# Reordered tables, gates and scaled results around two expert layers of a four-stage kernel

### Which function is being tuned?

```python
x = x + _L0_xattn_ref(ctx, ctx, _layernorm(x), ...)   # B=4, S=512, D=128, 16 heads, 5 sampled points
x = x + _L0_ffn_ref(_layernorm(x), ...)               # 32 experts, top 4, inner size 96
x = x + _L1_xattn_ref(_layernorm(x), ctx, ctx, ...)   # 154 keys, 16 heads
x = x + _L1_ffn_ref(_layernorm(x), ...)               # 8 experts, top 2, inner size 512

def _L0_ffn_ref(...):
    _, topk_ids = jax.lax.top_k(scores + e_bias[None, :], K)      # K = 4
    topk_w = topk_w / jnp.sum(topk_w, axis=1, keepdims=True)
    ...
    a = jax.nn.silu(g) * u * combine[:, :, None]

def _L1_ffn_ref(...):
    pi = _sinkhorn(-logits)                                       # 20 iterations
    _, top_idx = jax.lax.top_k(pi, TOP_K)                         # TOP_K = 2
    ...
    for k in range(TOP_K):
        out = out + y[top_idx[:, k], n_ar] * pi[:, k:k + 1]
```

### What does the change do?

It moves the second half's mask ahead of the first half's rows and the last keys behind the rankings; puts all 32 zero fills on SyncE and reads the first four tile positions before its other waits; opens the reads of `x0` after five key pieces instead of eight; sums the first tile table by five shifted additions; has GpSimd make `Kb2`; moves the last batch's shares into the pair loop; moves the first tail of values from pair 1 to pair 8; reorders the second tile table, with one product on ScalarE and lanes released in fours; loads four expert numbers at once; and has ScalarE scale part 1 of every batch instead of both parts of two.

```diff
--- before.py
+++ after.py
@@ -65,17 +65,19 @@
 XPAIRS, YPAIRS = 6, 3
-TAIL_PAIR = 1
+TAIL_PAIR = 8
 KV_BANKS = (7, 5)
...
 XB0, YB0 = 12, 6
+X0_KEYS = -(-XB0 * D // (NG // 2 * M))
 SHIFTED = (0, 1, 7, 13, 19)
...
 PAD_ROW = K1 * TOKENS
-SCALED_RESULTS = ((2, (0, 1)), (3, (0, 1)))
+SCALED_RESULTS = tuple((b, (1,)) for b in range(B))
+LANES_MADE = 4
 GATHERED = [16 * K0 * B] * QT + [0] * 2
@@ -485,23 +487,29 @@
+            def rows_from(i):
+                _, rows = nc.values_load_multi_w_load_instructions(tabi[0:1, 0, i:i + 4], [mybir.EngineType.SP], min_val=0, max_val=XS_ROWS - P,
+                                                                   skip_runtime_bounds_check_because=TABLE_IN_RANGE)
+                return list(rows)
+
             def load_tile(i):
-                if i % 4 == 0:
-                    _, rows4[:] = nc.values_load_multi_w_load_instructions(tabi[0:1, 0, i:i + 4], [mybir.EngineType.SP], min_val=0, max_val=XS_ROWS - P,
-                                                                              skip_runtime_bounds_check_because=TABLE_IN_RANGE)
+                if i % 4 == 0 and i:
+                    rows4[:] = rows_from(i)
                 sp.dma_start(x0[:, i % XB0, :], xs[bass.ds(rows4[i % 4], P)]).then_inc(s["tile_in%d" % (i % XB0 // 2)], 16)
             sp.wait_ge(s["tables_made"], 1)
-            for e in range(0, E0 // 2, 4):
-                _, rows = nc.values_load_multi_w_load_instructions(efilli[0:1, e:e + 4], [mybir.EngineType.SP], min_val=0, max_val=XS_ROWS - P)
+            for e in range(0, E0, 4):
+                _, rows = nc.values_load_multi_w_load_instructions(efilli[0:1, e:e + 4], [mybir.EngineType.SP], min_val=0, max_val=XS_ROWS - P,
+                                                                   skip_runtime_bounds_check_because=TABLE_IN_RANGE)
                 for row in rows:
                     sp.dma_start(xs[bass.ds(row, P)], nil[:]).then_inc(s["fill_out"], 16)
+            sp.wait_ge(s["tables_made"], 2)
+            rows4 = rows_from(0)
             sp.wait_ge(s["fill_out"], 16 * (E0 + EXPERT_LOADS))
+            sp.wait_ge(s["key_sums"], 2 * X0_KEYS)
+            sp.wait_ge(s["kbd_ready"], X0_KEYS)
             for j in range(2):
                 sp.wait_ge(s["scattered%d" % j], SCATTERED[j])
-            sp.wait_ge(s["tables_made"], 2)
-            sp.wait_ge(s["kbd_ready"], 4 * B)
-            rows4 = []
             for i in range(XB0):
@@ -644,6 +652,11 @@
                                  cx[:, b, P + 1:P + 33].unsqueeze(1).to_broadcast([D, GH, 32])).then_inc(s["tails"], 1)
+            pads = Kb2[:].rearrange("p b g (j m) -> p (b g j) m", j=GH)
+            pool.memset(pads[:, :, M - P:].bitcast(F32), 0.0).then_inc(s["zeros_made"], 1)
+            pool.wait_ge(s["key_sums"], 4 * B)
+            pool.wait_ge(s["kbd_ready"], 2 * B)
+            pool.tensor_copy(pads[:, :, 0:M - P], Kbd[:].rearrange("p b g j m -> p (b g j) m")[:, :, P:M].bitcast(F32)).then_inc(s["zeros_made"], 1)
             pool.wait_ge(s["yrows_made"], 1)
@@ -829,7 +842,7 @@
                     act.activation(rsc[:, ts], rsc[:, ts], ACT.Exp, scale=-1.0).then_inc(s["scored"], 1)
-                for i in range(3):
+                for i in range(6):
                     keys(i)
@@ -876,14 +889,9 @@
             last_post()
-            keys(3)
-            act.wait_ge(s["tables_made"], 1)
-            for e in range(E0 // 2, E0, 4):
-                _, rows = nc.values_load_multi_w_load_instructions(efilli[0:1, e:e + 4], [mybir.EngineType.Activation], min_val=0,
-                                                                   max_val=XS_ROWS - P, skip_runtime_bounds_check_because=TABLE_IN_RANGE)
-                for row in rows:
-                    act.dma_start(xs[bass.ds(row, P)], nil[:]).then_inc(s["fill_out"], 16)
-                i = (e - E0 // 2) // 4 + 4
+            for b in range(2):
+                values(b)
+            for i in (6, 7):
                 keys(i)
@@ -906,6 +914,8 @@
+            act.wait_ge(s["key_sums"], 4 * B)
+            act.wait_ge(s["kbd_ready"], 2 * B)
             high_pair(0)
@@ -1012,6 +1022,8 @@
             act.preload_act_table_set("silu_and_others")
+            act.wait_ge(s["tiles_made"], 1)
+            act.activation(tiles_of[:, :, 1, :], tiles_of[:, :, 0, :], ACT.Identity, scale=pcol[:, 0:1]).then_inc(s["tiles_made"], 1)
@@ -1249,20 +1262,23 @@
                 chosen_experts(1, HALVES[1])
+                masks(HALVES[1])
                 rows_of(0, HALVES[0])
-                masks(HALVES[1])
                 rank = rows_of(1, HALVES[1])
...
-            def last_shares():
+            def last_shares(n):
                 b = B - 1
                 w = w0all[:, b * QT:(b + 1) * QT, :]
...
@@ -1364,16 +1380,17 @@
             ntile, skip, ends = tn[:, 1, :], tn[:, 2, :], tn[:, 3, :]
-            c.tick(dve.tensor_tensor(tbelow[:, 0], irow[:, 0:E0].unsqueeze(1).to_broadcast([P, E0, E0]),
-                                     irow[:, 0:E0].unsqueeze(2).to_broadcast([P, E0, E0]), ALU.is_le))
...
-            c.link(dve.tensor_tensor(tbelow[:, 1], tbelow[:, 0], ntile.unsqueeze(1).to_broadcast([P, E0, E0]), ALU.mult))
-            c.link(dve.reduce_sum(ends, tbelow[:, 1], AX_X))
-            c.link(dve.tensor_scalar(tpast[:, 0, :], ends, pcol[:, 0:1], None, ALU.is_le))
+            c.link(dve.tensor_copy(counts[:, 16:], tni[:]))
+            c.tick(dve.tensor_copy(ntile, counts[:, 16:]))
+            c.tick(dve.tensor_scalar(skip, counts[:, 16:], -float(P), float(REGION), ALU.mult, ALU.add))
+            for n in range(5):
+                done, more = tsum[:, n % 2], tsum[:, 1 - n % 2]
+                c.link(dve.tensor_tensor(more[:, 16:], done[:, 16:], done[:, 16 - 2 ** n:16 + E0 - 2 ** n], ALU.add))
...
@@ -1389,22 +1406,17 @@
-            last_shares()
             for i in range(1, LOW_PIECES):
                 low_weights(i)
-            c.link(dve.memset(Kb2[:].bitcast(F32), 0.0))
             for i in range(2 * B):
...
                                          op0=ALU.mult, op1=ALU.add).then_inc(s["key_sums"], 1)
-                dve.wait_ge(s["key_sums"], i + 1)
+                dve.wait_ge(s["key_sums"], 2 * i + 1)
                 dve.tensor_tensor(Kbd[:, b, gs_, 0:GH // 2, 0:M], ktmp[:, i].unsqueeze(2).to_broadcast([P, 2, GH // 2, M]),
-                                  band(M, GH // 2), ALU.mult)
-                dve.tensor_tensor(Kb2[:, b, gs_, :].rearrange("p g (j m) -> p g j m", j=GH)[:, :, :, 0:M - P],
-                                  ktmp[:, i, :, P:M].unsqueeze(2).to_broadcast([P, 2, GH, M - P]), band(M - P, GH), ALU.mult)\
-                   .then_inc(s["kbd_ready"], 1)
+                                  band(M, GH // 2), ALU.mult).then_inc(s["key_sums"], 1)
@@ -1436,6 +1448,8 @@
                     dve.tensor_tensor(h0[:, m % 2], s0[:, m % 2], up, ALU.mult).then_inc(s["h0_ready"], 1)
+                if 4 <= m < 4 + 2 * 3 and m % 2 == 0:
+                    last_shares((m - 4) // 2)
                 if 16 <= m < 16 + 2 * 6 and m % 2 == 0:
@@ -1648,40 +1662,39 @@
             c.settle()
-            c.link(dve.reduce_sum(pos[:], pose[:], AX_X))
-            c.link(dve.tensor_copy(posi[:, 0, :], pos[:].rearrange("p k t -> p (k t)")))
+            with nc.allow_low_precision("sums of one whole number and zeros"):
+                c.link(dve.reduce_sum(posi[:, 0, :].rearrange("p (k t) -> p k t", k=K1), pose[:], AX_X))
             c.tick(dve.tensor_scalar(posi[:, 1, :], posi[:, 0, :], P - 1, None, ALU.bitwise_and))
...
             lane, tile = posf[:, 0, :], posf[:, 1, :]
+            wide = [P, K1 * NT, TILES]
+            dve.tensor_tensor(tiles_of[:, :, 0, :], tile.unsqueeze(2).to_broadcast(wide),
+                              irow[:, 0:TILES].unsqueeze(1).to_broadcast(wide), ALU.is_equal).then_inc(s["tiles_made"], 1)
             for n in range(K1 * NT):
                 last = dve.tensor_scalar(lane_of[:, n, :], irowb[:], lane[:, n:n + 1], None, ALU.is_equal)
-                if n % 8 == 7:
+                if n == 0:
+                    dve.wait_ge(s["tiles_made"], 1)
+                    dve.tensor_tensor(tiles_of[:, :, 2, :], tiles_of[:, :, 0, :],
+                                      irow[:, 0:K1 * NT].unsqueeze(2).to_broadcast(wide), ALU.mult).then_inc(s["tiles_made"], 1)
+                if n % LANES_MADE == LANES_MADE - 1:
                     last.then_inc(s["lanes_made"], 1)
-            wide = [P, K1 * NT, TILES]
-            c.link(dve.tensor_tensor(tiles_of[:, :, 0, :], tile.unsqueeze(2).to_broadcast(wide),
-                                     irow[:, 0:TILES].unsqueeze(1).to_broadcast(wide), ALU.is_equal))
-            dve.tensor_scalar(tiles_of[:, :, 1, :], tiles_of[:, :, 0, :], pcol[:, 0:1], None, ALU.mult).then_inc(s["tiles_made"], 1)
-            dve.tensor_tensor(tiles_of[:, :, 2, :], tiles_of[:, :, 0, :],
```

(114 more changed lines are left out.)

### What does the profiler show before the change?

One profiled execution on the slowest core, in us unless ns is written; L12 is line 12 of the kernel. 1 busy time (PEld: TensorE's weight loads), 2 busy tenths in 40 slices (PEclk: granted clock), 3 DMA queues, 4 the chain that ended last, 5 costly groups with the idle time before them and its releaser, 6 DMA issues.

```text
span 883.8 us, 13713 instructions
## 1 busy us (share of the span) xinstructions
PE 612.9 (69%) x3901; PEld 388.4 (44%) x3929; DVE 583.3 (66%) x1481; ACT 434.9 (49%) x929; POOL 413.2 (47%) x434
## 2 busy tenths in 40 slices
PE   4588888788788361999936787777742122999990
PEld 2244334334334331889803333434421111888880
DVE  2766789889897986577524657886646666444443
ACT  2396777787898254555511354535231010455552
POOL 3317437478686775000067887745200001667741
PEclk9998989999999585999955889988875555999996
DMA  5597987665783041555316111000030000111115
GB/s 166 190 296 252 309 267 257 209 218 182 237 271 118 30 138 52 139 145 152 114 48 237 27 27 43 13 0 13 1 119 0 1 0 9 46 46 49 47 32 151
DMA packets 82752, 102.82 MB, mean 116 GB/s; under 512 B 11317, under 2 KB 66169, under 8 KB 82298
## 3 DMA queue, kind: packets, MB, share of 16 engines
q1 hardware_dynamic: 58618, 80.05, 28.0%
q0 software_dynamic: 6592, 13.51, 5.2%
q10 hardware_dynamic: 17472, 8.39, 3.3%
HBM read 82.25 MB, written 19.66 MB: 115 GB/s over the span
## 4 chain that ended last, share of the span: by engine, by line
PE 38%; DVE 30%; ACT 9%; DMA 7%; POOL 6%; issue 6%; SPq 2%; ACTq 0%; DVEq 0%; POOLq 0%
DMA oh<-index 4%; PE PS L2175 4%; POOL yb L656 3%; PE PS L2153 3%; PE PS L2158 3%; DVE nmx L1477 3%; DVE oh L1327 2%; PE PS L2166 2%; PE PS L1983 2%; PE PS L2058 2%; PE PS L2056 2%; PE PS L1889 2%; PE PS L2107 1%; PE PS L1884 1%; PE PS L1933 1%
## 5 line engine op out<-in xcount | busy, mean ns | idle before, releaser
L656 POOL DMA_INDIRECT yb<-ys,yrow x64 | 61.2, 956 | 119.3 <-DMA ys<-y 97.2
L722 POOL DMA_INDIRECT xg<-xrows,tok x39 | 37.6, 964 | 107.1 <-DVE tok L1684 95.5
L1327 DVE TENSOR_SCALAR oh<-oh,pcol 128x2048 bf16<-128x2048 bf16 x80 | 68.8, 859 | 20.1 <-DMA oh<-index 19.1
L615 POOL DMA_INDIRECT xs<-xn,row x64 | 71.7, 1121 | 18.2 <-issue 13.6
L1884 PE MATMUL PS<-oh,T 128*128 128x512 bf16 x212 | 64.0, 406 | 19.6 <-ACT oh L840 16.6
L1889 PE MATMUL PS<-oh,T 128*32 128x512 bf16 x960 | 72.0, 409 | 0.5 <-issue 0.4
L839 ACT ACTIVATE oh<-oh,pcol 128x512 bf16<-128x512 bf16 x80 | 57.9, 723 | 14.9 <-DMA oh<-index 14.9
L1898 PE MATMUL PS<-ident,gs 128*128 128x128 f32 x320 | 54.9, 297 | 8.2 <-ACT vv L861 7.7
L840 ACT ACTIVATE oh<-oh,pcol 128x512 bf16<-128x512 bf16 x80 | 57.8, 722 | 2.6
L1477 DVE TENSOR_REDUCE nmx<-PS 128x4 f32<-128x616 f32 x64 | 48.8, 793 | 13.1 <-PE PS L2024 12.7
L1898 PEld LDWEIGHTS PS<-ident,gs 128*128 128x128 f32 x320 | 35.5, 147 | 45.5 <-issue 42.3
(11 more groups left out here) (415 smaller groups left out, 1736.3 us busy)
## 6 DMA issues: line engine op xcount, KB each, us to landing
oh<-index SPq DMA_DIRECT2D x80, 512.0 KB, 3.6
oh<-index SPq DMA_DIRECT2D x80, 128.0 KB, 4.7
x<-xs SPq DMA_DIRECT2D x96, 64.0 KB, 2.0
ys<-y ACTq DMA_DIRECT2D x48, 128.0 KB, 2.1
w0r<-in_w SPq DMA_DIRECT2D x8, 384.0 KB, 5.8
xs<-nil SPq DMA_DIRECT2D x8, 256.0 KB
wg1r<-in_wg SPq DMA_DIRECT2D x1, 2048.0 KB, 8.5
wu1r<-in_wu SPq DMA_DIRECT2D x1, 2048.0 KB, 13.9
```

The source lines that it names most:

```text
L615: pool.indirect_dma_start(xs[:], bass.IndirectOffsetOnAxis(ap=row0[:, QT * b + t, k:k + 1], axis=0), xn1[:, b % 2, t, :], None).then_inc(s ...
L656: pool.indirect_dma_start(yb[:, b % 2, t, k, :], None, ys[:], bass.IndirectOffsetOnAxis(ap=yrow0[:, QT * b + t, k:k + 1], axis=0))\
L1327: dve.tensor_scalar(main, main, pcol[:, 0:1], None, ALU.is_equal).then_inc(s["oh_main"], 1)
```

### What were the times without the change?

| what | before |
|---|---|
| median of three runs | 876.88 us |
| profiled execution, its own time | 885.73 us |
| its span | 883.8 us |
| busy PE / DVE / ACT / POOL | 612.9 / 583.3 / 434.9 / 413.2 us |
| 300 to 350 us: PE, DVE, ACT, POOL busy | 22.60, 40.98, 24.67, 35.94 us; granted clock 0.64 |
| 350 to 375 us: PE, DVE, ACT, POOL busy | 23.83, 13.66, 13.27, 0.00 us; granted clock 0.89 |
| 700 to 750 us | 9.74, 33.29, 4.27, 2.92 us; granted clock 0.53 |
| 750 to 800 us | 49.72, 21.37, 24.88, 33.26 us; granted clock 0.95 |
| 800 to 884 us | 63.29, 35.23, 36.20, 40.16 us; granted clock 0.90 |

### What was expected?

The prediction took serial stretches of the path that sets the end as the bound: 4 + 0.5 + 4.5 + 0.5 + 2.3 = 11.8 us off 876.9 gives 865 us; predicted 865.5 us, range 859 to 872.

### What happened to the run time?

Change in run time: -1.2%.

The changed kernel takes 867.62 us (median of 20 runs) beside 877.53 us for the kernel before on the same chip: ratio 0.9877, 95% interval 0.9856 to 0.9899, which is 8.9 to 12.6 us less. The ratio leaves out slow executions, over 1.5% above the fastest of their kernel, and the medians keep them, so the medians alone differ by 9.9 us and the ratio gives 10.8.

A forecast was written before the change was run, and what follows sets the result against it.

The forecast's parts named there:

- The first term: Start of the first experts: reads of reordered rows open at GpSimd's last scatter landing, 342 instead of 345.98 us, 4 us saved.
- later first rows: Ahead of the last scatter: about 0.5 us of later start because the second mask goes ahead of the first rows.
- The fills: All 32 on SyncE before the first experts: end near 338, just inside; at 0.85 us each 345, giving 869 us.
- Tail values and shares: First experts' pair loop: tail values at pair 8 save about 1 us of slow TensorE work; shares give back about 0.5.
- Second tile table: Before the second experts: TensorE runs under the compares, about 3.9 us saved, and 0.6 more from earlier token numbers.
- Second experts: Second experts' loop: TensorE busy nearly throughout, so four expert numbers in one load give 0.5 us at most.
- way to the other side: Second experts, 112 us: granted clock lower by a seventh once TensorE starts earlier, 16 us, giving 881 us; slower 0.04.
- End: End of the kernel: one part per batch lets ScalarE and VectorE scale side by side, about 2.3 us saved.

### Why was the prediction right, and which terms were off?

**The main cause.** The change takes serial work off three waits that lie on the path. Measured inside the profiles: the first pair of the first experts comes 6.6 us sooner after the residual add (47.2 to 40.6 us), the token numbers of the second experts 4.2 us sooner after the picks (18.1 to 13.9 us), and the last store 2.2 us sooner after the last product (17.5 to 15.3 us). Alone, these parts took 6.1, 3.3 and 4.2 us off the kernel. The forecast was a sum of 11.8 us and a time of 865.5 us; measured were 10.8 us (8.9 to 12.6) and 867.62 us.

That the sum came so close is in part luck. The first term was 2.6 us too small. Against it stand the second experts, 1.2 us longer instead of 0.5 shorter, 1.0 us more between the last scores and the picks that nobody forecast, and 0.5 us of tail values and shares that no trace shows.

**First experts: too small, and another engine at the gate.** The forecast said that VectorE's last key piece would no longer open the reads of reordered rows, that the landing of GpSimd's last scatter would, at 342 on the old kernel's time scale, and put the saving at 4 us. That VectorE left the path is right: with the shares given back to it, 2 us more work there, the first pair came at the same 40.6 us. But in the changed kernel's two profiles the reads waited for ScalarE, which makes the second half of each key piece's bands: they began 0.2 us behind the fifth piece's last band, 37.9 us after the residual add, when the scatter had landed 1.2 to 1.5 us before. The forecast had no term for those bands. Before the change they hid behind VectorE's pieces. Now they begin only after the copy of the last values, whose products ran on TensorE at half clock until 331.6.

In four other kernels (one with the tail values back at pair 1, three with added products that nobody reads) the bands were done some 6 us sooner. There the forecast's mechanism held: the reads began 0.2 us after the scatter landed, and the first pair came at 39.5 to 39.9 us. Two of these four (the one with the tail values, and one with products only before the second experts) have nothing added or moved ahead of the first pair, so which engine comes last there differs between profiles of the same work. In the late ones TensorE made the values at half clock; what decides that stays open.

The scatter itself was mis-sized too. The forecast had it landing 40 us after the residual add; in the changed kernel that was 36.7 us. Three pieces make the difference: the forecast counted 2.2 us from the end of the scatter instruction, where 1.5 us passed (0.7 us); it kept the scatter's end, which moved 2.1 us forward (start at 34.2 instead of 36.0 us, length 0.98 instead of 1.27 us); and it added 0.5 us for later first rows. Much of the earlier start comes from taking the small banded tile off VectorE: with it back, the scatters lengthened from 0.98 to 1.26 us and the last one started 1.6 us later than in the changed kernel, 0.8 to 1.1 us later than in the four others. A busy VectorE was a second cost for GpSimd.

The Trainium skill, page "SBUF — State Buffer", section "SBUF: two separate sides", says that VectorE and GpSimd share a pair of memory ports under an exclusive lock, held for a whole instruction; a VectorE instruction with two inputs in SBUF takes part only against a GpSimd instruction that reads SBUF. The traces agree in that a scatter's step became VectorE's loop, 1.57 us, with the small product back, and was 1.28 us without; they don't show the port itself.

**The fills did not get in the way.** The forecast feared 0.85 us for each fill on one queue and expected them to end at 338 on the old kernel's time scale. They took 0.66 us each, 20.97 us for 32, and were out 35.3 us after the residual add, which is 337.2 on that scale.

**Tail values and shares: not seen.** Forecast +1 and -0.5 us in the pair loop. With the tail values back at pair 1 the loop took 88.6 us, with the shares taken out of it 87.7 us, among 87.6 to 89.1 us for kernels that have the changed loop and start it at half clock. Within that spread of 1.5 us neither term can be told from zero.

**Second tile table: right in mechanism and size.** Forecast 4.5 us, measured 4.2. TensorE's 3.34 us behind the compares shrank to 0.59 us.

**Second experts: wrong by sign.** The forecast gave 0.5 us at most to four numbers in one load, because TensorE is busy there nearly throughout. Alone it measured 114.7 us against 114.6, nothing. In the whole change this stage takes 115.8 us, 1.2 more. TensorE starts it at 1.2 GHz, and stayed there until 738.7 us in the changed kernel, 7.4 us after its first turn, against 5.9 us before. Over the eleven profiles without added products the two go together: the stage takes 114.1 us where the clock rises 4.7 us after the first turn, 114.6 to 114.9 us at 5.5 to 5.9 us, and 115.3 to 115.8 us at 6.7 to 7.4 us. Nine products of 512 columns while it waited for the rows brought the stage to 112.8 us. This is the clock that the forecast named as its way to the other side, but 1.2 us of it and not 16. Why the clock rises later with the whole change than with the table alone (114.8 us, 5.5 us after the turn) stays open.

The Trainium skill, page "TensorE: Matmul & The Clock Gate", section "What's actually happening", says that the clock passed to the array depends on how busy the array has been recently. The windows agree: half the clock after a wait with no products, full clock from the first tiles where products ran up to them.

**End: right.** Forecast 2.3 us, measured 2.2 in the whole change and 2.5 alone in the profiles.

**Off the account.** Last scores to picks took 80.1 us instead of 79.1 in the changed kernel and in nearly all kernels with its first part. No run tests why.

### What carries over to other kernels?

Before adding up what a gate releases, list every event that it waits for with its own time, also those that now hide behind the latest: the saving ends at the second latest. Here that was ScalarE's fifth piece of bands, for which the forecast had no term, and in other profiles the landing of GpSimd's last scatter, 2.2 us after the start of its instruction and not after its end. Work taken off VectorE can also shorten GpSimd's instructions beside it, so compare the steps of both while they run side by side. After a change that lets TensorE start a stage sooner, read its granted clock in the first microseconds of that stage; products that nobody reads, run up to the moment when data land, took 2.2 and 2.7 us off two stages.

### What did the runs show of the hardware that I had not expected?

- GpSimd's indirect scatters lengthened beside VectorE's work: from 0.96 us to 1.26 us, in step with VectorE's loop of 1.57 us, with three VectorE instructions per turn; to 0.98 us with two; to 1.36 us beside long subtractions of 1.70 us each.
- The last scatter's rows landed 2.2 to 2.7 us after the start of its instruction, which is 1.3 to 1.7 us after its end.
- The granted clock was still 1.00 in windows with no product at all (336 to 339 us, after products until 334.4) and 0.51 in the next. Products placed too early are lost: 87.9 us for the first experts with twenty at once, 86.0 with the same kind spread until the rows landed.
- ScalarE's bands ended some 6 us later in profiles in which TensorE made the values at half clock (last band started 40.1 us after the residual add, granted clock 0.50 between 323 and 332 us, against 33.8 to 34.2 us), and the first pair 0.7 to 1.2 us later (40.6 and 40.7 against 39.5 to 39.9 us).
